# Attention and expert routing in one kernel: stage 1's rank matmuls, masks, x1, rstd2 and scatters in another order

### What does this kernel compute?

```python
x = x + jnp.tanh(g_xattn[0]) * _L0_xattn_ref(_layernorm(x), ctx_4096, Wq, bq, Wk, bk)
x = x + jnp.tanh(g_ffn[0]) * _L0_ffn_ref(_layernorm(x), W_gate, b_gate, W_e, b_e)

# _L0_xattn_ref(text, features, ...)
Q = jnp.einsum('btx,dx->btd', text, Wq) + bq
K = jnp.einsum('bpx,dx->bpd', features, Wk) + bk
attn = jax.nn.softmax(jnp.einsum('btd,bpd->btp', Q, K) * scale, axis=-1)
return jnp.einsum('btp,bpd->btd', attn, features)

# _L0_ffn_ref(x, ...), 8 experts
logits = x @ W_gate + b_gate
_, top_idx = jax.lax.top_k(logits, 2)
y_all = jax.nn.relu(jnp.einsum('bsd,edh->bseh', x, W_e) + b_e)
y = jnp.take_along_axis(y_all, top_idx[..., None], axis=2)
return y.mean(axis=2)
```

### What was edited?

TensorE's ranks move behind the second attend, and the first counts behind the scores of that group. VectorE does half of the split of a after masks_index and half after masks_hot, then both x1 tiles and their bn_stats, then reads the ranks, ends the statistics and does the places. GpSimd does rstd2 ahead of all four scatters, where it stood between the second and the third.

```diff
             def stats2(g):
-                dve.drain()
-                for j in range(TJ):
-                    nc.vector.bn_stats(st2[:, j], x_sb[:, ds(g % XR, 1), j]).then_inc(st2_step, 1)
+                stats2_tiles(g)
+                stats2_end(g)
...
                     masks_index(g - 1)
+                if ahead:
+                    lo_a(g + 2, 0)
+                if not first:
                     masks_hot(g - 1)
+                if ahead:
+                    lo_a(g + 2, 1)
+                if not first:
                     masks_sum(g - 1)
-                if ahead:
-                    for j in range(TJ):
-                        lo_a(g + 2, j)
+                x1_tile(g, 0)
+                x1_tile(g, 1)
+                stats2_tiles(g)
                 if not first:
                     read_ranks(g - 1)
                     taken_first(g - 1)
+                stats2_end(g)
+                if not first:
                     places(g - 1)
-                x1_tile(g, 0)
-                if not first:
                     taken_second(g - 1)
-                x1_tile(g, 1)
-                stats2(g)
...
             def group(g):
-                if g >= 2:
-                    scatter(g - 2, (0, 1))
                 if g >= 1:
                     rstd2_of(g - 1)
                 if g >= 2:
-                    scatter(g - 2, (2, 3))
+                    scatter(g - 2)
                 pieces(g + 1, (3,))
...
             g = GROUPS - 1
-            scatter(g - 2, (0, 1))
             rstd2_of(g - 1)
-            scatter(g - 2, (2, 3))
+            scatter(g - 2)
             rstd2_of(g)
...
             def group(g, parity, first, ahead, second=False):
+                scores(g, first)
                 if isinstance(g, int) and g == AHEAD + 1:
                     counts(AHEAD - 1, AHEAD)
-                scores(g, first)
...
                 transpose_c(1 - parity, 0)
-                if not first:
-                    ranks(g - 1).then_inc(ranks_done, 1)
                 attend(g, parity, 0)
...
                 transpose_c(1 - parity, 1)
                 attend(g, parity, 1)
+                if not first:
+                    ranks(g - 1).then_inc(ranks_done, 1)
```

More of the change, by code:

```diff
@@ L845, in x1_tile, with stats2_tiles @@
                                                x_sb[:, ds(g % XR, 1), j], ALU.mult, ALU.add).then_inc(x1_ready, 1)
-            def stats2(g):
+            def stats2_tiles(g):
                 dve.drain()
@@ L850, in stats2, with stats2_end @@
                     nc.vector.bn_stats(st2[:, j], x_sb[:, ds(g % XR, 1), j]).then_inc(st2_step, 1)
+            def stats2(g):
+                stats2_tiles(g)
+                stats2_end(g)
+            def stats2_end(g):
                 dve.drain()
@@ L1031, in _, with scatter @@
             rstd1_of(1)
[L1033 to L1044, removed]
+            def scatter(g):
+                pool.wait_ge(place_known, g + 1)
+                pool.wait_ge(h_ready, TJ * g + TJ)
+                if g == 0:
+                    pool.wait_ge(tail_filled, 1)
+                    pool.wait_ge(const_done, CONSTS)
+                nc.gpsimd.tensor_copy(h_sb[:, g % 2, :, D:USED].bitcast(i32),
+                                      token[:, TJ * g:TJ * g + TJ, None]).then_inc(token_copied, 1)
+                pool.wait_ge(token_copied, g + 1)
+                for n in range(TJ * TOPK):
                     pool.indirect_dma_start(out=rows_dram, out_offset=bass.IndirectOffsetOnAxis(ap=place[:, g % 2, n:n + 1], axis=0),
@@ L1095, in _ @@
             turn(0, 0)
-            scatter(g - 1, range(TJ * TOPK))
+            scatter(g - 1)
             for b in range(1, BU):
                 turn(b, b)
-            scatter(g, range(TJ * TOPK))
+            scatter(g)
             for b in range(BU, EARLY):
```

### What did one profiled run look like?

The page is one execution under the profiler, slowest core; times in us unless marked ns, Lnnn a source line. Parts: engine busy times, 40 slices in busy tenths (PEclk is TensorE's granted clock), DMA queues, the critical chain, the costliest instruction groups (busy, mean ns, idle before and its releaser), DMA issues.

```text
span 333.4 us, 6405 instructions
## 1 busy us (share of the span) xinstructions
PE 277.1 (83%) x1658; PEld 225.4 (68%) x1659; DVE 189.8 (57%) x512; ACT 109.3 (33%) x261; POOL 156.5 (47%) x156
## 2 busy tenths in 40 slices
PE   3999899988989898987989970998878889889900
PEld 1449887978888797876778850786766667668700
DVE  1047186798978887974686840464444445545510
ACT  1043675838383747431231200121111211211100
POOL 3026273659585767723064721333334354353550
PEclk9999899999999999997999996799999999999965
DMA  6999802749485750749576996677777877797881
GB/s 215 331 346 388 266 4 70 246 114 333 166 279 192 250 221 32 244 127 342 206 163 164 220 225 157 161 133 141 132 126 128 152 106 154 148 138 145 100 105 19
DMA packets 30469, 59.95 MB, mean 180 GB/s; under 512 B 4912, under 2 KB 4912, under 8 KB 30256
## 3 DMA queue, kind: packets, MB, share of 16 engines
q0 software_dynamic: 8304, 20.06, 30.9%
q1 hardware_dynamic: 17104, 30.45, 28.4%
q10 hardware_dynamic: 5040, 9.20, 10.7%
HBM read 36.75 MB, written 28.45 MB: 196 GB/s over the span
## 4 chain that ended last, share of the span: by engine, by line
PE 37%; DMA 27%; issue 9%; DVE 8%; SPq 7%; POOL 3%; DVEq 2%; ACT 2%; ACTq 1%; POOLq 0%
DMA out_rows<-y_sb,add_at 25%; PE gb L1123 5%; PE gb L1125 5%; PE gb L1124 5%; PE sc L1221 4%; SPq L399 4%; PE mb L1185 4%; PE tp L1117 3%; PE sc L1232 3%; PE gb L1132 3%; PE sc L1132 2%; POOL out_rows L1075 2%; DVEq L703 2%; SPq L412 1%; SPq L413 1%
## 5 line engine op out<-in xcount | busy, mean ns | idle before, releaser
L1075 POOL DMA_INDIRECT out_rows<-y_sb,add_at x39 | 61.4, 1574 | 84.3 <-ACT add_at L542 52.2
L990 POOL TENSOR_TENSOR we_lo<-we_raw,we_hi 128x512 fp32r<-128x512 f32 x32 | 40.9, 1291 | 9.4 <-ACT we_hi L434 8.8
L1123 PE MATMUL gb<-we_hi,xT_hi 128*128 x88 | 37.6, 427 | 8.6 <-DVE xT_lo L904 8.1
L904 DVE TENSOR_TENSOR xT_lo<-tp,xT_hi 128x512 fp32r<-128x512 f32 x39 | 26.8, 686 | 30.2 <-ACT xT_hi L535 29.5
L535 ACT CAST xT_hi<-tp 128x512 fp32r<-128x512 f32 x39 | 22.9, 588 | 63.9 <-PE tp L1117 34.2
L1123 PE MATMUL sc<-we_hi,xT_hi 128*128 x68 | 29.1, 428 | 15.5 <-DVE xT_lo L904 15.1
L1123 PE MATMUL gb<-aT_hi,m_hi 128*128 128x256 f32 x128 | 38.2, 298 | 1.0 <-ACT gT L461 1.0
L1045 POOL DMA_INDIRECT rows_dram<-h_sb,place x32 | 33.3, 1041 | 8.9 <-issue 6.3
L1125 PE MATMUL gb<-aT_hi,m_lo 128*128 128x256 f32 x128 | 36.9, 288 | 0.0
L1124 PE MATMUL gb<-aT_lo,m_hi 128*128 128x256 f32 x128 | 36.8, 288 | 0.0
L995 POOL TENSOR_TENSOR rstd<-ve,half_neg 128x2 f32<-128x2 f32 x16 | 13.8, 862 | 47.4 <-DVE ve L612 25.1
(11 more groups left out here) (158 smaller groups left out, 575.7 us busy)
## 6 DMA issues: line engine op xcount, KB each, us to landing
rows<-rows_dram ACTq DMA_DIRECT2D x35, 256.5 KB, 2.8
we_raw<-in_L_ffn_W_e SPq DMA_DIRECT2D x8, 1024.0 KB, 9.2
x_sb<-in_x SPq DMA_DIRECT2D x8, 512.0 KB, 6.5
c_sb<-in_ctx SPq DMA_DIRECT2D x8, 512.0 KB, 5.3
out_rows<-x_sb SPq DMA_DIRECT2D x8, 512.0 KB
rows_dram<-rows_dram SPq DMA_DIRECT2D x8, 256.5 KB, 3.6
rows_dram<-in_x SPq DMA_DIRECT2D x1, 2048.0 KB, 17.0
be_sb<-in_L_ffn_b_e SPq DMA_DIRECT2D x1, 2048.0 KB, 11.1
```

What stands on the lines that cost most here:

```text
L904: nc.vector.tensor_tensor(xT_lo[:, u % XU], tbv[u % XU], xT_hi[:, u % XU].bitcast(fp32), ALU.subtract).then_inc(xT_lo_done, 1)
L990: nc.gpsimd.tensor_tensor(we_lo[:, ds(n, 1), :], we_raw[:, ds(n, 1), :], we_hi[:, ds(n, 1), :].bitcast(fp32), ALU.subtract).then_inc(w_lo_ ...
L1075: pool.indirect_dma_start(out=into, out_offset=bass.IndirectOffsetOnAxis(ap=add_at[:, u:u + 1], axis=0), in_=y_sb[:, u, :], in_offset=None ...
L1123: nc.tensor.matmul(dst, k_hi(k), rhs_hi(k), start=(k == 0), stop=False)
```

### How long did it take before?

| | before |
|---|---|
| median of 3 runs | 333.82 us (332.52 to 335.05) |
| profiled execution, its own time | 335.19 us |
| its span | 333.4 us |
| busy share of the span: PE / DVE / ACT / POOL | 83% / 57% / 33% / 47% |
| mean granted TensorE clock | 0.952 |
| chain that ended last: PE / DMA / DVE / POOL | 37% / 27% / 8% / 3% |

### Did it help?

New time over old: 1.0196, so slower.

The changed kernel takes 340.75 us (median of 4 runs, 338.23 to 343.04) beside 334.44 us before (332.52 to 335.13): a ratio of 1.0196, 95% interval 1.0107 to 1.0286, so it is slower. The profiled execution took 338.23 us, the fastest of the four, beside 335.19 us for the profiled execution before.

A forecast was written before the change was run, and what follows sets the result against it. It took a ring across GpSimd, ScalarE and VectorE to bound stage 1: 2.78 - 1.07 + 0.1 = 1.8 us a round, four times 7.2, less 0.7, about 6.5 us slower. Forecast 340.0 us, range 335.0 to 343.5.

The forecast's parts named there:

- the ring: Stage 1: GpSimd's rstd2, scatters, one piece, rstd1, ScalarE's norm and aT_hi, VectorE's aT_lo, x1, statistics; 15.9 us a group.
- 2.78 us of copy and scatters: GpSimd, stage 1: two scatters and the token-number copy, moved behind rstd2, start rstd1 about 7.8 us after it, not 4.98.
- The slack: VectorE before aT_lo: aT_hi's first half is ready at 114.42 but taken up at 115.49, so 1.07 us of lateness is absorbed.
- The size of a round's growth: Stage 1, groups 2 to 5: each round grows by 2.78 - 1.07 + 0.1 = 1.8 us, 7.2 us in all.
- this term: VectorE from aT_lo to the end of ve: masks cost 0.76 us, a wait and places go; about 0.1 us more a round.
- VectorE's wait of 0.36 us for the second attend: VectorE in stage 1, between aT_lo and the end of ve: this wait of 0.36 us was to go.
- The other rounds: Stage 1, groups without scatters: may gain 0.7 us together.
- Stage 2 moves with stage 1: Stage 2 starts from the lists of stage 1 and should move with it; no size of its own.

### Why was the prediction right?

The prediction was a loss of about 6.5 us, to 340.0 us, because all four scatters would stand between GpSimd's rstd2 and rstd1, on a ring of engines that bounds each round of stage 1 (the work on one group, counted from one rstd2 to the next). The kernel went from 334.44 to 340.75 us, and that is the main cause: with this reordering on GpSimd alone the kernel before took 341.66 us beside 333.34, and with two of the four scatters taken out of the ring again, to the end of GpSimd's round, the changed kernel took 328.78 us beside 334.98.

- *The ring and where it grows.* The forecast counted 2.78 us of copy and scatters that had filled a wait of GpSimd and would now stand ahead of rstd1, which was to come 7.8 us after rstd2 instead of 4.98. It came at 7.65. GpSimd was under half busy before and after (47% and 46%): it is the order, not the load.
- *The slack.* 1.07 us of this were to be swallowed, because VectorE's new order takes up aT_lo (the low part of a) ahead of the masks. In one of the four rounds that the change lengthens (17.68 us instead of 15.91) 1.32 us were swallowed: rstd1 was 2.67 us later and aT_lo 1.35. But the new order isn't what did it. With the reordering on GpSimd alone the masks still stand ahead of aT_lo, and yet VectorE waited 0.56 us for ScalarE's aT_hi: by the time that aT_hi came, the masks were done. The new order pays where rstd1 is not late: with two of the four scatters at the end of GpSimd's round, the rounds were 14.8 to 15.1 us instead of 15.9.
- *The size of a round's growth: 1.8 us in four rounds, 7.2 in all.* The profiled execution after the change has 9.56 us. Up to the start of aT_lo the four rounds grew by 5.06 us, where the forecast had 6.84. From there to the next rstd2 they grew by 4.50 us, where it had 0.4: this term was mis-sized. The forecast let VectorE's wait of 0.36 us for the second attend (the last product of the attention, one to a tile) go; in fact VectorE waits 0.74 to 2.11 us a round for the two attends. The sum had no term for TensorE's clock. In the changed kernel TensorE waits 1.70 to 1.97 us for a in these rounds, and the eight transposes of a behind that wait take up to 1.97 us instead of 1.12, at a granted clock of 0.83 to 0.88 over the stretches from 80 to 140 us, where before it was 1.00; in the longest round the attend behind them ran at the lower clock too. With matmuls of no use that fill the wait the clock stayed at 1.00, the waits for the attends fell to 0.29 us, and the four rounds grew by 6.3 us instead of 9.56. So these two traces put the price of the clock in stage 1 at 3.2 us or more; the medians of the whole time, 339.04 us with those matmuls and 340.75 without, don't settle it. The Trainium skill, page "TensorE: Matmul & The Clock Gate", section "What's actually happening", has TensorE's clock gated by how busy it has been, between 1.2 and 2.4 GHz; this trace agrees, since the clock stayed at 1.00 when the wait was filled.
- *The other rounds: 0.7 us gained.* They gained 2.9 us. 1.28 us in the round without scatters is the new order on TensorE and VectorE, since the reordering on GpSimd alone left it at 15.74 us. 1.41 us in the last round is not: there the reordering on GpSimd alone shows 13.11 us as well. Before, that round has a stretch of TensorE matmuls at 0.63 us apiece instead of 0.40 and a granted clock of 0.88. In the six kernels traced this round took 13.08 to 13.11 us where its clock was 1.00 and 14.49 to 14.62 where it was 0.88, in either order; what lowered the clock there was not tried.
- So the right total is in part luck: the loss was put 2.4 us too low and the gain 2.2 us too low, and the two nearly cancel. The forecast's own sum, 333.82 + 6.5, is 340.3 us, of which it made 340.0.
- *Stage 2 moves with stage 1.* Roughly: from the last rstd2 to the end of the span there were 167.0 us before and 164.9 after. These 2.1 us, and 1.5 us ahead of the first round counted, leave the two traces only 3.0 us apart, where the medians are 6.3 us apart.

### What carries over to other kernels?

In a ring across engines, ask of every in-order queue what stands between the instruction that the ring enters by and the one that it leaves by; work that had filled a wait outside the ring costs its length, less what slack there is behind it, once it is moved inside, however idle the engine (here 2.78 us of work made rstd1 2.67 us later and one round 1.77 us longer). Price a longer wait of TensorE also by the slower clock behind it. And when work is moved away on one engine, look at what then slides onto another engine's instructions: here two scatters at the end of GpSimd's round gained 1.3% on the kernel before (ratio 0.9871, 0.9769 to 0.9974), while ahead of the three pieces of that round they left it slower than before, at 337.67 us in the fastest of four runs, beside 333.34.

### What did the hardware show that was not expected?

VectorE's small instructions can be held up by GpSimd's elementwise work. masks_hot, which marks each token's chosen experts, took 0.27 us in the changed kernel, where the pieces of the split weights end as it does. With two scatters moved ahead of three pieces in a row it took 2.61 us and ended with them; with the same two scatters behind the pieces it took 0.18 to 0.28 us. The kernel before has the same on a smaller scale, GpSimd and VectorE in one round:

```profile
108.62 1.29 POOL L990 TENSOR_TENSOR we_lo<-we_raw,we_hi 128x512 fp32r<-128x512 f32 x1
```

```profile
108.45 1.50 DVE L611 TENSOR_SCALAR neg_mean<-mv 128x2 f32<-128x2 f32 x1
```

neg_mean, two numbers a partition, ends at 109.95 with the piece (109.91); in the changed kernel, where GpSimd is at the scatters then, it takes 0.17 us. That the changed kernel sheds this hold did not pay, since rstd1 stood behind the scatters anyway.

The Trainium skill, page "SBUF — State Buffer", section "SBUF: two separate sides", says that GpSimd and some VectorE instructions, among them those with two SBUF inputs while GpSimd reads SBUF, take a port pair by an exclusive lock, held for one whole instruction. The ends that coincide agree; that the lock is the cause is not shown beyond that. But masks_hot was held for 2.61 us, longer than one piece of about 1.3 us, so the boundaries between pieces in a row did not let it in. With the reordering on GpSimd alone it took 0.56 to 1.08 us in four rounds and ended about where the first of the pieces does, so there the boundary did.
